# Expert loop of a mixture-of-experts layer in 64-row tiles, one expert in each half of TensorE's array

## What was changed

An expert's slots, weights and hidden rows take 64 partitions, expert 0 the lower and expert 1 the upper. Gate and up run over four chunks of 64 features in place of two of 128, and down over hidden rows 0 to 63, 64 to 111 and 112 to 175 in place of two padded blocks; the products of the two experts alternate, each in its own half of the array rows and its own PSUM bank. Slots are transposed in blocks of 64. Both experts of a pair run at 192 slots if either has over 128 tokens. On each engine a step of a later pair now precedes one of an earlier pair: TensorE goes transposes (pair p+2), gate and up (p+1), down (p); ScalarE copies (p+2), silu (p+1), scale (p); VectorE copies and targets (p+2), products (p+1). The weights of a pair come in two DMAs and not three, with the zero padding of the 48-row block loaded too. `HP` is 64, `KC` is 4, `H_ROWS` is ((0, 64), (64, 48), (112, 64)).

```diff
 def full_of(eng, pair):
-    both = eng.value_load(kinds[P - 1:P, bass.ds(pair, 1)], min_val=0, max_val=3)
-    return both > 1, eng.snap(both % 2, min_val=0, max_val=1) > 0
+    return eng.value_load(kinds[P - 1:P, bass.ds(pair, 1)], min_val=0, max_val=3) > 0
 def full_number(eng, pair, e):
         step(P, REST)
     with eng.Else():
         step(P, 0)
+def own(e):
+    return slice(e * HP, (e + 1) * HP)
...
     def load_weights(q, u):
-        sp.dma_start(rgu[u], wgu_d[q]).then_inc(s_we[u], 16)
-        sp.dma_start(rda[u][0:FA], wda_d[q]).then_inc(s_we[u], 16)
-        sp.dma_start(rdc[u], wdc_d[q]).then_inc(s_we[u], 16)
+        sp.dma_start(rgu[u], wgu_d[q].rearrange("p (c m) -> p c m", c=KC)).then_inc(s_we[u], 16)
+        sp.dma_start(rd[u], wde_d[q].rearrange("p (k d) -> p k d", k=len(H_ROWS))).then_inc(s_we[u], 16)
     def load_slots(q, b, full):
         for e in range(2):
             def load(first, rest):
-                sp.dma_start(xe[0:first, b, e, 0], slots_p[q, e, 0:first]).then_inc(s_xe[b], 16)
+                sp.dma_start(xe[own(e), b, 0:2], slots_p[q, e, 0:first].rearrange(
+                    "(p j) r -> p j r", j=2)).then_inc(s_xe[b], 16)
                 if rest:
-                    sp.dma_start(xe[0:rest, b, e, 1], slots_p[q, e, P:CAP]).then_inc(s_xe[b], 16)
+                    sp.dma_start(xe[own(e), b, 2], slots_p[q, e, P:CAP]).then_inc(s_xe[b], 16)
                 else:
                     sp.sem_inc(s_xe[b], 16)
-            by_size(sp, full[e], load)
+            by_size(sp, full, load)
...
     def take_slots(b, n, full):
         def take(first, rest):
             act.wait_ge(s_te, n)
-            act.copy(xeT[:, b, 0, :, 0:first + rest], slots_in(0, first + rest)).then_inc(s_te0, 1)
+            for h in range(2):
+                ins = act.copy(xeT[own(0), b, :, h, 0:first + rest], slots_in(0, first + rest)[own(h)])
+            ins.then_inc(s_te0, 1)
         by_size(act, full, take)
+    def silus(b, n, full):
+        def both(first, rest):
+            size = first + rest
+            for e in range(2):
+                act.wait_ge(s_gue, n + e)
+                gates = ps[0:FA, 2 + 2 * e, 0:2 * CAP].rearrange("p (j n) -> p j n", j=2)
+                act.activation(sg[0:FA, b, e, :, 0:size], gates[:, :, 0:size], ACT.Silu).then_inc(s_se, 1)
+        by_size(act, full, both)
...
-    take_slots(0, 1, full_of(act, 0)[0])
+    first_full, second_full = full_of(act, 0), full_of(act, 1)
+    take_slots(0, 2, first_full)
+    take_slots(1, 4, second_full)
+    silus(0, 1, first_full)
     def body(q, turn, last):
-        full = full_of(act, q)
+        full, next_full = full_of(act, q), full_of(act, q + 1)
         for u in range(UNROLL):
-            b = u % 2
+            if u < UNROLL - 2 or not last:
+                after_full = full_of(act, q + (u + 2))
+                take_slots(u % 2, 2 * q + (2 * u + 6), after_full)
             if u < UNROLL - 1 or not last:
...
+                silus((u + 1) % 2, 2 * q + (2 * u + 3), next_full)
+            def weigh(first, rest):
+                act.wait_ge(s_de, 2 * q + (2 * u + 2))
+                act.wait_ge(s_added, q + (u + 1))
+                for e in range(2):
                     for j, m in ((0, first), (1, rest)):
                         if m:
                             ins = act.activation(ye[0:m, u, e, j], ps[0:m, 6 + e, j * D:(j + 1) * D], ACT.Copy,
                                                  scale=weight[0:m, u, e, j:j + 1])
                     ins.then_inc(s_ya, 1)
-                by_size(act, full[e], weigh)
-            full = next_full
+            by_size(act, full, weigh)
+            full, next_full = next_full, after_full
...
+    def transpose_slots(u, uses, pair, full):
+        pe.wait_ge(s_xe[u], 64 * uses)
+        if pair is not None:
+            pe.wait_ge(s_te0, pair)
+            pe.wait_ge(s_te1, pair)
+        def block(j, c):
+            for e in range(2):
+                lo = 2 * c * P + j * HP
+                mm = pe.transpose(ps[:, e, lo:lo + HP], xe[own(e), u, j, c * P:(c + 1) * P], ident[own(e), own(e)])
+            return mm
+        def blocks(first, rest):
+            for j in range((first + rest) // HP):
+                for c in range(DC):
+                    mm = block(j, c)
+            mm.then_inc(s_te, 2)
+        by_size(pe, full, blocks)
...
+    def gate_up(u, b, uses, pair, before, full):
+        pe.wait_ge(s_we[u], uses)
+        pe.wait_ge(s_te0, pair + 1)
+        pe.wait_ge(s_te1, pair + 1)
+        if before is not None:
+            pe.wait_ge(s_hc, before)
+        def step(first, rest):
+            n = first + rest
+            for bank, at, lo, m, s in ((2, 0, 0, FA, None), (2, CAP, 2 * FA, 2 * FC, s_gue), (3, 0, FA, FA, s_ue)):
+                if s is s_ue and before is not None:
+                    pe.wait_ge(s_he, before)
+                for c in range(KC):
+                    for e in range(2):
+                        mm = pe.matmul(ps[0:m, bank + 2 * e, at:at + n], rgu[u][own(e), c, lo:lo + m],
+                                       xeT[own(e), b, c // 2, c % 2, 0:n], start=c == 0, stop=c == KC - 1)
+                        if s is not None and c == KC - 1:
+                            mm.then_inc(s, 1)
+        by_size(pe, full, step)
+    def down(u, b, pair, full):
+        pe.wait_ge(s_ya, 2 * pair + 2)
+        pe.wait_ge(s_he, pair + 1)
+        def piece(j, m, k):
+            for e in range(2):
+                at = slice(e * HP, e * HP + H_ROWS[k][1])
+                mm = pe.matmul(ps[0:m, 6 + e, j * D:(j + 1) * D], hid[at, b, k, j * P:j * P + m], rd[u][at, k],
+                               start=k == 0, stop=k == len(H_ROWS) - 1)
+            return mm
+        def others(first, rest):
+            mm = piece(0, P, 2)
+            for k in range(len(H_ROWS) if rest else 0):
+                mm = piece(1, rest, k)
+            mm.then_inc(s_de, 2)
+        piece(0, P, 0)
+        piece(0, P, 1)
+        by_size(pe, full, others)
+    first_full, second_full = full_of(pe, 0), full_of(pe, 1)
+    transpose_slots(0, 1, None, first_full)
+    transpose_slots(1, 1, 1, second_full)
     pe.wait_ge(s_fa, sum(kind not in BY_DVE for kind, _ in JOBS))
-    pe.wait_ge(s_hz, 1)
+    gate_up(0, 0, 32, 0, None, first_full)
     def body(q, turn, last):
-        full = full_of(pe, q)
+        full, next_full = full_of(pe, q), full_of(pe, q + 1)
         for u in range(UNROLL):
...
+            if u < UNROLL - 2 or not last:
+                after_full = full_of(pe, q + (u + 2))
+                transpose_slots((u + 2) % UNROLL, turn + ((u + 2) // UNROLL + 1), q + (u + 2), after_full)
             if u < UNROLL - 1 or not last:
...
+                gate_up((u + 1) % UNROLL, (u + 1) % 2, 32 * turn + 32 * ((u + 1) // UNROLL + 1), q + (u + 1), q + (u + 1), next_full)
+            down(u, u % 2, q + u, full)
+            full, next_full = next_full, after_full
...
     def take_slots(u, uses, n, added, full, region=None):
         b = u % 2
...
+        def take(first, rest):
+            dve.wait_ge(s_te, n)
+            for h in range(2):
+                ins = dve.tensor_copy(xeT[own(1), b, :, h, 0:first + rest], slots_in(1, first + rest)[own(h)])
+            ins.then_inc(s_te1, 1)
+            dve.wait_ge(s_xe[u], 64 * uses)
+            if added is not None:
+                dve.wait_ge(s_added, added)
+            for e in range(2):
+                for j in range((first + rest) // HP):
+                    to, at = own(j % 2), slice(j // 2, j // 2 + 1)
+                    far = dve.tensor_scalar(target[to, u, e, at], xe[own(e), u, j, D:D + 1], FAR, None, ALU.add)
+                    ins = dve.tensor_copy(weight[to, u, e, at], xe[own(e), u, j, D + 1:D + 2])
+            if region is not None:
+                far.then_inc(s_far, 1)
+                dve.wait_ge(s_far, region + 1)
+                for e in range(2):
+                    for j, m in ((0, first), (1, rest)):
+                        if m:
+                            at = target[0:m, u, e, j:j + 1]
+                            ins = dve.tensor_scalar(at, at, TOKEN_BITS, 2 * region + e,
+                                                    ALU.bitwise_and, ALU.bitwise_or)
+            ins.then_inc(s_meta, 2)
+        by_size(dve, full, take)
+    def inners(b, pair, full):
+        def step(first, rest):
+            n = first + rest
+            for e in range(2):
+                dve.wait_ge(s_se, 2 * pair + (e + 1))
+                ins = dve.tensor_tensor(hid[own(e), b, 2, 0:n], ps[FC:2 * FC, 2 + 2 * e, CAP:CAP + n],
+                                        sg[0:FC, b, e, 1, 0:n], ALU.mult)
+            ins.then_inc(s_hc, 1)
+            dve.wait_ge(s_ue, 2 * pair + 2)
+            for e in range(2):
+                for k, (lo, rows_in) in enumerate(H_ROWS[:2]):
```

(100 more changed lines are left out.)

## The program it belongs to

```python
scores = softmax(x @ gate_w.T); topk_w, topk_idx = top_k(scores, 6)      # x: 1024 x 256
buf = zeros((64, 192, 256)).at[se, pos_c].add(x[st])                     # slots of each expert
g = einsum('ecd,efd->ecf', buf, w_gate); u = einsum('ecd,efd->ecf', buf, w_up)   # f: 176
eo = einsum('ecf,edf->ecd', silu(g) * u, w_down)
y = zeros_like(x).at[st].add(eo[se, pos_c] * weight)                     # + shared expert
```

## The kernel as it stood

| | before |
|---|---|
| time, median of 3 (us) | 452.56 (451.47 to 455.33) |
| profiled execution, its own time (us) | 452.47 |
| its span (us) | 450.8 |
| mean granted TensorE clock | 0.974 |
| TensorE matmuls busy, share of the span | 410.1 us, 91% |
| VectorE, ScalarE, GpSimd busy | 253.5, 153.8, 177.1 us |
| gate and up products, L953 | x768, 103.3 us |
| down products, L971 and L972 | x158 each, 48.5 and 47.1 us |
| transposes of slots, L863 | x158, 23.2 us |
| VectorE product, L1348, mean | 309 ns |
| VectorE targets and weights, L1319 and L1321, mean | 149 and 144 ns |

### Its profile

How to read it: one execution, slowest core, us unless ns; L and a number is a source line. 1 busy time by engine, 2 the same in 40 slices (tenths; PEclk the granted TensorE clock), 3 DMA queues, 4 the chain that set the end, 5 groups by cost and what they waited for, 6 DMA issues and landing times.

```text
span 450.8 us, 9002 instructions
## 1 busy us (share of the span) xinstructions
PE 410.1 (91%) x2012; PEld 301.1 (67%) x2015; DVE 253.5 (56%) x674; ACT 153.8 (34%) x322; POOL 177.1 (39%) x184
## 2 busy tenths in 40 slices
PE   0999999899789898999699999999999999999684
PEld 0544444348674564468588898998888888897463
DVE  4999999999988979121023332433333313342356
ACT  1794021111147545112114343443344334343001
POOL 8980000038302187777304344342534342535100
PEclk9999999999899899899869999999999999999998
DMA  7999999981020022222337997999789957934993
GB/s 256 325 324 276 336 391 409 310 266 56 1 65 0 2 94 96 104 89 90 85 96 238 289 278 218 298 301 298 245 260 304 294 170 254 292 118 123 421 409 131
DMA packets 49662, 97.05 MB, mean 215 GB/s; under 512 B 6765, under 2 KB 24933, under 8 KB 49633
## 3 DMA queue, kind: packets, MB, share of 16 engines
q1 hardware_dynamic: 43632, 85.17, 59.1%
q0 software_dynamic: 5856, 11.54, 7.4%
q10 hardware_dynamic: 144, 0.01, 0.0%
HBM read 60.95 MB, written 39.93 MB: 224 GB/s over the span
## 4 chain that ended last, share of the span: by engine, by line
PE 46%; DVE 21%; POOL 10%; issue 8%; DMA 8%; ACT 3%; POOLq 2%; SPq 1%; ACTq 0%; DVEq 0%
PE ps L953 18%; POOL slots L554 9%; PE ps L971 7%; PE ps L972 6%; PE ps L766 5%; DMA R<-parts 4%; PE ps L778 3%; PE ps L863 3%; DVE A L1154 3%; DVE ring L1077 2%; DMA parts<-H,target 2%; DVE ring L1072 2%; DVE H L1031 1%; DVE W L1077 1%; DVE A L1121 1%
## 5 line engine op out<-in xcount | busy, mean ns | idle before, releaser
L569 POOL DMA_INDIRECT parts<-H,target x73 | 70.4, 964 | 120.0 <-ACT H L731 63.6
L953 PE MATMUL ps<-A,ring 128*112 128x128 f32 (+3 forms) x768 | 103.3, 292 | 1.1 <-issue 1.1
L953 PEld LDWEIGHTS ps<-A,ring 128*112 128x112 f32 (+1 forms) x768 | 98.4, 185 | 8.2 <-issue 7.1
L1348 DVE TENSOR_TENSOR H<-ps,L 64x128 f32<-64x128 f32 (+1 forms) x64 | 19.8, 309 | 114.6 <-ACT L L720 111.9
L554 POOL DMA_INDIRECT slots<-R,addr_u x48 | 48.9, 1018 | 30.5 <-issue 30.5
L731 ACT ACTIVATE H<-ps,weight 128x256 f32<-128x256 f32 (+1 forms) x79 | 35.7, 471 | 55.0 <-PE ps L972 54.2
L971 PE MATMUL ps<-ring,L 112*128 112x256 f32 (+1 forms) x158 | 48.5, 388 | 0.4 <-DVE L L1351 0.4
L972 PE MATMUL ps<-ring,H 128*128 128x256 f32 (+1 forms) x158 | 47.1, 379 | 0.0
L720 ACT ACTIVATE L<-ps 112x256 f32<-112x256 f32 (+1 forms) x64 | 26.1, 409 | 52.2 <-PE ps L953 49.6
L790 PE MATMUL ps<-xT,W 128*128 128x512 f32 (+1 forms) x88 | 39.0, 596 | 2.9 <-DVE H L1031 1.6
L538 POOL TENSOR_TENSOR A<-A 128x512 f32<-128x512 f32 x4 | 10.8, 2699 | 65.9 <-DVE A L1121 65.9
(11 more groups left out here) (168 smaller groups left out, 581.5 us busy)
## 6 DMA issues: line engine op xcount, KB each, us to landing
ring<-in_wgu SPq DMA_DIRECT2D x32, 704.0 KB, 4.8
slots<-zeros SPq DMA_DIRECT2D x1, 12384.0 KB, 51.4
A<-slots SPq DMA_DIRECT2D x64, 129.0 KB, 3.3
ring<-in_wda SPq DMA_DIRECT2D x32, 224.0 KB, 4.9
parts<-zeros SPq DMA_DIRECT2D x1, 6144.0 KB, 65.1
R<-parts SPq DMA_DIRECT2D x8, 768.0 KB, 11.8
late<-zeros SPq DMA_DIRECT2D x1, 4096.0 KB, 37.2
ring<-in_wdc SPq DMA_DIRECT2D x32, 128.0 KB, 5.2
```

What stands on the lines that cost most here:

```text
L569: pool.indirect_dma_start(out=out, in_=ye[0:m, u, e, j], out_offset=bass.IndirectOffsetOnAxis(ap=target[0:m, u, e, j:j + 1], axis=0), in_o ...
L953: mm = pe.matmul(out, rgu[u][:, e, c, lo:lo + m], xeT[:, b, e, c, 0:n], start=c == 0, stop=c == DC - 1)
```

## A guess before measuring

TensorE was taken to bound the expert loop. From 452.5 us, less 11 saved, plus 76 for idle TensorE in the round trip and 8 for third scatters of full pairs, it summed to 525 us, range 495 to 580.

## On the chip

Run time went up by 28.6%.

The kernel after takes 580.51 us (579.81 to 585.25) beside 452.19 us before: 1.2855 times the time, 95% interval 1.2807 to 1.2902. It is slower, as forecast, and ends half a microsecond above the range of 495 to 580, with 128 us of loss where 73 were forecast.

What follows compares the result with a forecast made beforehand.

Steps and rivals of the forecast that it cites:

- the saving: TensorE's expert loop: about 11 us less in all, mostly from 19 small pairs at 4.16 us each in place of 4.81.
- The round trip: VectorE's preparation of pair p+2 waits for GpSimd's landed count before products of p+1: TensorE idle 5.4 us, twice per turn, 76 us.
- some tens: TensorE's clock: if lower after the idle stretches, it would add some tens of us, outside the 525 us sum.
- The halves of the array: TensorE, small pair: if halves overlap, gate and up stay 2.64 us, down 1.30, transposes 0.22; if not, total exceeds 600 us.

## Afterwards

### Why the prediction was right in direction and too low

**The main cause.** The kernel after is 128 us slower because VectorE now waits for the count of landed pairs before it multiplies the next pair's gate and up, and TensorE waits for those products. With VectorE's targets and weights put one pair later and all else kept, the kernel took 466.65 us in place of 580.51. That wait, with the lower clock that it brings, is 114 of the 128 us.

**Where the forecast fell short.** Of the 55 us between 525 and 580.51, some 30 lie in the wait and the clock (84 us put, 114 measured) and some 25 in the saving (11 us gained put, 14 lost measured).

**The round trip was foreseen, and nearly its size.** The prediction said that GpSimd counts a pair only after it has scattered a pair that has just left down, that this happens twice in each of seven turns, and that TensorE has only transposes to cover it: 76 us and some 8 for pairs with a third scatter. The profile shows 14 waits of TensorE for VectorE's products, 89.7 us in all, the longest 7.7, so 6 us above the 84.

**The first step that failed is the clock.** The prediction kept TensorE's full clock in its sum and named a lower one only as a possibility of "some tens". In the trace of the kernel after, TensorE stands idle for about six microseconds, the granted clock falls from 1.00 to 0.50 meanwhile, and gate and up with 128 slots then take 4.3 to 5.5 us in place of 2.85. Over the 14 waits that is 33.9 us, read from their durations. With identity products of 128 columns filling the idle time, 12 of the 14 steps took about their full-clock duration (2.90 us, or about 4.15 with 192 slots) although their products and operands were the same, so the clock and not the operands made them slow. That run was no faster (580.47 us), as the filler brought pauses of its own. The Trainium skill describes the pattern in "TensorE: Matmul & The Clock Gate" (section "HAM oscillation — how this bites in real kernels"): an engine that waits in each step falls back each time and starts the next step slowly. The trace agrees, with 14 waits and 14 slow steps. The waits and the slow steps add up to 124 us where the run without the waits gave 114 back: 3.4 us of slow steps and some 4 us of longer pauses are left in that run, and executions of one kernel differ by a few us.

**The halves of the array do work side by side.** The prediction took 4.16 us for a small pair; away from the waits the trace shows 4.22 us, beside 4.81 before. The page "TensorEngine Tiling (Array Packing)" of the Trainium skill ("Key Properties") says that different tiles can load weights and multiply in parallel. The trace agrees: 48 records of 64 rows take 2.85 us where 24 of 128 rows took 2.80.

**The second step that failed is the saving of 11 us.** With the long waits removed the kernel still is 14 us behind the kernel before, not 11 ahead. TensorE's work did shrink: from the first gate and up to the last down it is busy for 181.9 us, beside 188.3 before, though two gate and up steps there ran slowly and took 3.4 us more. But that stretch lasts 196.2 us and not 189.2, as TensorE is idle for 14.3 us of it, beside 0.9. Most of this is 9.6 us in eight pauses ahead of transposes, seven of them at a turn's start, that the trace ascribes to no other engine; before, TensorE paused at two turn starts of that stretch only, for 0.15 and 0.28 us. The first gate and up also begins 2.6 us later (229.62 and not 227.06), because two pairs are now transposed ahead of it and the second of them waited 2.5 us for its slots, and the work behind the loop takes 2.4 us longer. Why the pause at a turn's start grew is open: no run tried it. It is not a load of instructions by DMA in at least five of the eight, as the instruction queues start no packet between 267 and 408 us, where these five lie.

**What it was not.** VectorE's longer work (309 us busy and not 253) is no bound: the run at 466.65 us has all of it. Nor are the tiles: put back into the old order of steps they took 489.56 us (one execution), where down waits 41.2 us for its own pair's products, 1.3 us in each of 32 pairs, and the long waits are gone.

### What to carry to other kernels

When a step is moved ahead on an engine that works in order, follow every wait that the step carries with it, not only its data: a buffer's release that had a whole product step beside it can land on the path of the next one. A wait between engines costs its length and, where it leaves TensorE idle for microseconds, the slow products behind it too; count both. Split a step whose first part is urgent from a second part that waits, and put the waiting part behind the work that others need.

### What had not been expected of the hardware

- Shorter pauses than the 14 waits also came before a lower clock. With VectorE's targets put one pair later, TensorE paused for 1.36 us and 0.32 us around its transposes at a turn's start; the granted clock was 0.50 from 308 to 311 us, and gate and up took 4.54 us in place of 2.85. Other pauses of 1.07 to 1.15 us at turn starts left it at 2.90, and one of 1.59 us left a gate and up with 192 slots at 4.16.
- TensorE was shown as busy throughout while identity products of 64 columns ran for 17.33 us, and the granted clock stayed at 0.50 over them. It rose only in the gate and up behind them.
- Such 64-row products of 64 columns took 57 ns a record at the full clock (9.15 us for 160), no less than those with 128 columns (5.52 us for 96, 58 ns; gate and up 2.68 us from start to start for 48, 56 ns).
